# A changed order of layer 0's convolution, and matmuls without use at ten places of layers 1 to 3

## The edit

In layer 0: the convolution's generators get one more step after each of the three output parts; its two banks are kept by all three parts and dropped after the last; the lower rows of `va` are computed by VectorE in `dve_join`, no longer by GpSimd in `pool_join`; the wait for them stands at the head of `pe_conv`, without matmuls before it; the ahead part has one more step between group norm and layer norm, and the six matmuls before the layer norm go; two are put before the transposes of the gates; the banks of `lin` are those that the first `up` matmuls of the next image free. In layers 1 to 3, `spin` issues matmuls without use (128x256 f32) before the waits: per image 7 (group norm of layer 1), 4, 3, 3, 5 and 5 (layer 1), 10 (layer 2, one of the eight blocks), 6 (group norm of layer 3), 8 and 5 (layer 3), 56 in all.

```diff
@@ -384,6 +384,11 @@
...
+def spin(pe, C, ps, n):
+    for _ in range(n):
+        pe.matmul(ps[:, 0:256], C["B36"], C["PH"][:, 0].rearrange("p a b -> p (a b)"), start=True, stop=True)
+
@@ -434,6 +439,7 @@
...
         pe.wait_ge(*free)
+        spin(pe, self.C, ps, {"gn1": 7, "gn2": 0, "gn3": 6}[self.nm])
         pe.wait_ge(*S(D, b, "aggr"))
@@ -672,6 +678,7 @@
...
         yield from self.gn.dve(dve, b, xn, [(f"x_in{b % 2}", b, 2), ("prep0", "all")])
+        yield
         yield from self.dve_layer(dve, b)
@@ -698,7 +707,6 @@
...
             mean.append(ps)
-        self.pe_spin(pe, mean[0], 6)
         pe.wait_ge(*S("gn0_dve", b, "out", 1))
@@ -870,7 +878,8 @@
...
         act.wait_ge(*S("store", "decay", b - 1))
-        act.wait_ge(*S("parts", b - 1, "lower"))
+        act.wait_ge(*S("parts", b - 1, "last"))
+        act.wait_ge(*S("lower", b - 1))
         act.wait_ge(*S("gate_pe", b, "in"))
@@ -939,6 +948,7 @@
...
                 pe.wait_ge(*free)
+                self.pe_spin(pe, gt, 2)
                 pe.wait_ge(*S("gate_dve", b, "a"))
@@ -976,6 +986,7 @@
...
         pool.wait_ge(*S("laid_pe", b - 1, 1, 2))
+        pool.wait_ge(*S("parts", b - 1, "last"))
         pool.memset(self.gs, 0.0).then_inc(*S.mark("zero", "gates", b))
@@ -1280,7 +1291,8 @@
...
         for n in (0, 2, 1):
-            ps, free = B.take(("lin", b, n), ("join_act", b, n))
+            by = ("join_act", b, n)
+            ps, free = B.on(B.at("up", b + 1, len(lin) // 2, len(lin) % 2), ("lin", b, n), by) if b + 1 < self.NB else B.take(("lin", b, n), by)
             pe.wait_ge(*free)
@@ -1323,6 +1335,13 @@
...
             dve.tensor_tensor(inner, r16(B("down", b, n)[:, :]), r16(sl[:, n, :]), AL.add).then_inc(*S.mark("join_dve", b, "y", n))
+            if n == 2:
+                va = self.va[b % 2]
+                for q, (i, j, op) in enumerate(((0, 2, AL.subtract), (1, 2, AL.add), (2, 1, AL.subtract), (3, 1, AL.subtract))):
+                    if q == 0:
+                        dve.wait_ge(*S("join_dve", b, "y", 2))
+                    t = dve.tensor_tensor(va[:, q, 17:34, :], self.ya[:, 17:34, i:i + 31:2], self.ya[:, 17:34, j:j + 31:2], op)
+                t.then_inc(*S.mark("lower", b))
             run(some(self.filter, 4 if n == 2 else 2))
@@ -1346,7 +1365,7 @@
...
         pool.memset(yb, 0.0).then_inc(*S.mark("zero", "pad", b))
-        for key, r0, r1 in (("upper", 0, 17), ("last", 0, 34), ("lower", 17, 34)):
+        for key, r0, r1 in (("upper", 0, 17), ("last", 0, 34)):
             if key == "last":
@@ -1357,9 +1376,7 @@
...
             else:
-                pool.wait_ge(*S("join_dve", b, "y", 0 if key == "upper" else 2))
-                if key == "lower":
-                    pool.wait_ge(*S("parts", b, "last"))
+                pool.wait_ge(*S("join_dve", b, "y", 0))
                 for q, (i, j, op) in enumerate(parts):
@@ -1378,15 +1395,14 @@
...
         pe.wait_ge(*S("prep0", "u", 1, 3))
+        pe.wait_ge(*S("parts", b, "last"))
+        pe.wait_ge(*S("lower", b))
         for n in range(3):
...
             for q, by in enumerate(("first", "y")):
-                ps, free = B.hold(("conv", b, n, q), ("conv_dve", b, n, by))
+                ps, free = B.hold(("conv", b, n, q), ("conv_dve", b, n, by), B.at("conv", b, n - 1, q) if n else None)
                 pe.wait_ge(*free)
                 banks.append(ps)
-            if n == 0:
-                self.pe_spin(pe, banks[0], 6)
-                pe.wait_ge(*S("parts", b, "lower"))
             out = [banks[q in (1, 2)][:, 256 * (q in (2, 3)):256 * (q in (2, 3)) + 256] for q in range(4)]
@@ -1402,8 +1418,9 @@
...
                     yield
-            for q in range(2):
-                B.drop(("conv", b, n, q))
+            yield
+        for q in range(2):
+            B.drop(("conv", b, 2, q))
@@ -1426,13 +1444,14 @@
...
             dve.bn_stats(self.stats[:, n, b, :], self.yo[:, n, :]).then_inc(*S.mark("conv_dve", b, n))
+            yield
...
         S, dst = self.S, self.dram["y"][b]
-        yield from skip(12)
+        yield from skip(13)
         sp.wait_ge(*S("conv_dve", b, 1, "y"))
         sp.dma_start(dst[0:128, :].rearrange("c (h n) -> c h n", h=2), self.yo[:, 0:2, :]).then_inc(*S.landed(f"y_top{b % 2}", b))
-        yield from skip(6)
+        yield from skip(7)
         sp.wait_ge(*S("conv_dve", b, 2, "y"))
@@ -1457,9 +1476,10 @@
...
             run(some(p, 8))
-            run(some(g, 2))
+            run(some(g, 1))
             run(p)
-            weave((scan(b), 24), (g, 12))
+            run(some(g, 1))
+            weave((scan(b), 24), (g, 16))
             if b + 1 < NB:
@@ -1484,8 +1504,8 @@
...
         self.pool_setup(e)
-        self.stages(NB, lambda b: skip(12), lambda b, part: skip(3), lambda b: self.pool_project(e, b), lambda b: self.pool_chunks(e, b),
-                    lambda b, part: skip(8), lambda b: self.pool_join(e, b), lambda b: skip(18))
+        self.stages(NB, lambda b: skip(13), lambda b, part: skip(3), lambda b: self.pool_project(e, b), lambda b: self.pool_chunks(e, b),
+                    lambda b, part: skip(8), lambda b: self.pool_join(e, b), lambda b: skip(21))
@@ -2098,6 +2118,7 @@
...
         pe.wait_ge(*free)
+        spin(pe, C, ps, 4)
         pe.wait_ge(*S("u_act", b, "sq"))
@@ -2108,10 +2129,12 @@
...
         def turns(p):
-            pe.wait_ge(*S("u_act", b, "theta"))
             for h in range(2):
...
                 pe.wait_ge(*free)
+                if p == 0 and h == 0:
+                    spin(pe, C, ps, 3)
+                pe.wait_ge(*S("u_act", b, "theta"))
                 pe.matmul(ps[:, :], C["PH"][64 * h:64 * h + 64, p, h, :], u[64 * h:64 * h + 64, :], start=True, stop=True).then_inc(*S.mark("ph_pe", b, p, h))
@@ -2131,9 +2154,11 @@
...
                 sd, h = k // 2, k % 2
-                pe.wait_ge(*S("sin_act", b, p))
                 two = [B.take(("circ1", b, p, k, hh), ("sq_act", b, 2 * (4 * p + k) + hh)) for hh in range(2)]
                 pe.wait_ge(*two[0][1])
+                if p == 0 and k == 0:
+                    spin(pe, C, two[0][0], 3)
+                pe.wait_ge(*S("sin_act", b, p))
                 pe.wait_ge(*two[1][1])
@@ -2158,10 +2183,12 @@
...
         def rows(side, g):
-            pe.wait_ge(*S("vec_act", b, "qv2"))
             for h in range(2):
...
                 pe.wait_ge(*free)
+                if side and g == 0 and h == 0:
+                    spin(pe, C, ps, 5)
+                pe.wait_ge(*S("vec_act", b, "qv2"))
                 pe.matmul(ps[0:96, :], C["SL"][:, 2 * side + g, :], qv[:, H(h)], start=True, stop=True).then_inc(*S.mark("rows_pe", b, side, g, h))
@@ -2195,6 +2222,10 @@
...
                 r = slice(32 * j, 32 * j + 32)
+                if n == 3:
+                    o, free = B.on(3, ("out1", b, 0), ("att_act", b, "num", 0, 1))
+                    pe.wait_ge(*free)
+                    spin(pe, C, o, 5)
                 ps, free = B.on(n % 3, ("score", b, n), ("p_act", b, n))
@@ -2202,7 +2233,7 @@
...
             p, tb = t // 16, t % 8
-            if tb == 0:
+            if tb == 0 and t:
                 _, free = B.on(3 + t // 8 % 2, ("out1", b, t // 8), ("att_act", b, "num", t // 8, 1))
@@ -2436,6 +2467,8 @@
...
             pe.wait_ge(*free)
+            if c == 3:
+                spin(pe, C, ps, 10)
             pe.wait_ge(*S("weigh", b, c))
@@ -2648,6 +2681,8 @@
...
             pe.wait_ge(*free)
+            if u < 2:
+                spin(pe, P.C, ps, 8 - 3 * u)
             pe.wait_ge(*S("diag", b, J))
```

## What the kernel has to compute

```python
x = x + L0(_gn(x)); x = x + L1(_gn(x)); x = x + L2(_gn(x)); x = x + L3(_gn(x))

# L0: mLSTM block over the 1024 tokens, then a 3x3 convolution, batch norm, leaky ReLU
h = layernorm(seq, ln_w, ln_b)
x_in, z = split(h @ w_up + b_up)                    # 384 each
x_act = silu(causal depthwise conv of 4 taps(x_in) + conv_b)
q, k, v = x_act @ w_q, x_act @ w_k, x_in
i_pre, f_pre = concat(q, k, v) @ w_i + b_i, concat(q, k, v) @ w_f + b_f
hs = mlstm_scan(q, k, v, i_pre, f_pre)              # 12 heads of 32, a scan over tokens
hn = per-head norm(hs) * mh_w + mh_b
x1 = seq + ((hn + skip * x_act) * silu(z)) @ w_down + b_down
x2 = silu(seq @ w_lin + b_lin)
y = conv3x3(x1 + x2, conv2_w) + conv2_b
y = leaky_relu((y - mean(y over batch)) / sqrt(var + 1e-5) * bn_g + bn_b, 0.01)

# L1: 6 heads; 6 angles a token by tanh, two small quantum circuits, Z measurements
theta = pi * tanh((u - mean(u)) / std(u)),  u = tokens @ preproj_w.T + preproj_b
q, k = layernorm(zq @ q_proj_w.T + q_proj_b), layernorm(zk @ k_proj_w.T + k_proj_b)   # 4 wide
out = attn_gate * softmax(-(qn + kn - 2 q k) / tau) @ v       # 1024 x 1024 a head

# L2: deformable 3x3 depthwise convolution: offsets by a convolution, bilinear sampling
# L3: 1x1 to 2*510 channels, 2x2 FFT filter, depthwise 3x3, gelu(x1) * x2, 1x1 back to 192
```

## Baseline

| what | value |
|---|---|
| median of 3 runs | 8942.14 us (8922.89 to 8949.22) |
| profiled execution: time, span | 8917.94 us, 8916.1 us |
| TensorE busy | 7552.5 us (85%) |
| VectorE, ScalarE, GpSimd busy | 5688.6 (64%), 3843.4 (43%), 2242.6 us (25%) |
| 0 to 3000 us (layer 0): TensorE busy, granted clock | 2740.40 us, 0.96 |
| 3525 to 8916 us (layers 1 to 3): TensorE busy, granted clock | 4446.13 us, 0.87 |
| mean of one of layer 0's matmuls without use, 128x256 f32 (line 679) | 434 ns |
| chain of work that ended last: TensorE, VectorE | 38%, 15% of the span |

### Profiler output for the unedited kernel

How to read it: one execution, slowest core, us unless ns; L and a number is a source line. 1 busy time by engine, 2 the same in 40 slices (tenths; PEclk the granted TensorE clock), 3 DMA queues, 4 the chain that set the end, 5 groups by cost and what they waited for, 6 DMA issues and landing times.

```text
span 8916.1 us, 97110 instructions
## 1 busy us (share of the span) xinstructions
PE 7552.5 (85%) x35726; PEld 3579.6 (40%) x35726; DVE 5688.6 (64%) x9661; ACT 3843.4 (43%) x7430; POOL 2242.6 (25%) x1862
## 2 busy tenths in 40 slices
PE   7999999999999975678888888878888888888867
PEld 4555555555555541133333333333333333333333
DVE  5666666656666655366766766766766766666664
ACT  4444445545544432443344354354354344344320
POOL 1222222222222210041241231242142142143152
PEclk9999999999999985788888889989888988888988
DMA  2111111111111120044444444444454354354365
GB/s 63 36 36 36 38 40 47 42 41 41 40 37 36 36 76 28 4 147 120 123 151 126 117 151 128 116 156 134 108 163 132 107 156 140 106 153 147 100 206 148
DMA packets 244217, 849.84 MB, mean 95 GB/s; under 512 B 46412, under 2 KB 49176, under 8 KB 243360
## 3 DMA queue, kind: packets, MB, share of 16 engines
q1 hardware_dynamic: 150272, 388.71, 16.3%
q0 software_dynamic: 92160, 453.06, 15.8%
q10 hardware_dynamic: 1312, 1.87, 0.1%
HBM read 602.10 MB, written 89.68 MB: 78 GB/s over the span
## 4 chain that ended last, share of the span: by engine, by line
PE 38%; DVE 15%; issue 4%; DMA 4%; ACT 4%; SPq 2%; POOL 1%; another core or an unknown queue 0%; DVEq 0%; ACTq 0%; POOLq 0%
PE ps L2212 8%; PE ps L2657 5%; PE ps L2442 4%; DVE arena L1913 4%; PE ps L2201 4%; PE ps L2668 2%; PE ps L2638 2%; DMA arena<-img,arena 2%; PE ps L2328 2%; PE ps L2140 2%; SPq L2691 2%; POOL arena L2475 1%; PE ps L2126 1%; DMA arena<-arena 1%; DVE arena L2372 1%
## 5 line engine op out<-in xcount | busy, mean ns | idle before, releaser
L2475 POOL DMA_INDIRECT arena<-img,arena x1152 | 1390.6, 1207 | 2795.4 <-DMA img<-arena 1809.0
L2372 DVE SCALAR_TENSOR_TENSOR arena<-arena 128x384 f32<-128x384 f32 x1152 | 752.1, 653 | 637.5 <-DMA arena<-img,arena 557.6
L1913 DVE TENSOR_REDUCE arena<-ps 128x2 f32<-128x1024 f32 x768 | 894.8, 1217 | 328.8 <-PE ps L2181 325.9
L2068 ACT ACTIVATE arena<-ps 128x512 f32<-128x512 f32 x1536 | 828.6, 600 | 515.7 <-PE ps L2201 396.2
L2212 PE MATMUL ps<-arena 128*64 128x512 f32 x3072 | 941.4, 699 | 0.0
L2657 PE MATMUL ps<-arena 128*64 128x512 f32 x3072 | 820.3, 660 | 132.1 <-DMA arena<-arena 75.0
L990 POOL TENSOR_TENSOR arena<-arena 128x512 f32<-128x512 f32 x384 | 443.3, 1160 | 1877.6 <-DMA arena<-decay 1877.4
L2442 PE MATMUL ps<-arena 128*96 128x128 f32 x4608 | 626.7, 294 | 84.6 <-DVE arena L2361 69.4
L2442 PEld LDWEIGHTS ps<-arena 128*96 128x96 f32 x4608 | 574.1, 178 | 284.1 <-issue 283.7
L2201 PE MATMUL ps<-arena 32*128 32x512 bf16 x1536 | 423.0, 426 | 188.9 <-issue 113.9
L1125 DVE TENSOR_TENSOR arena<-ps,arena 128x512 f32<-128x512 f32 x384 | 265.5, 691 | 449.8 <-issue 259.4
(11 more groups left out here) (346 smaller groups left out, 12523.4 us busy)
## 6 DMA issues: line engine op xcount, KB each, us to landing
arena<-arena SPq DMA_DIRECT2D x1024, 144.5 KB
arena<-decay SPq DMA_DIRECT2D x384, 256.0 KB, 3.3
img<-arena SPq DMA_DIRECT2D x162, 384.0 KB, 2.7
arena<-img,arena POOLq DMA_INDIRECT x1152
arena<-y SPq DMA_DIRECT2D x16, 768.0 KB, 6.6
arena<-x SPq DMA_DIRECT2D x16, 768.0 KB
out<-arena SPq DMA_DIRECT2D x16, 768.0 KB
arena<-x SPq DMA_DIRECT2D x16, 512.0 KB, 5.2
```

What stands on the lines that cost most here:

```text
L1913: dve.tensor_reduce(out, self.wides[B.at("max", b, g, n, h) // 2].rearrange("p (a b) -> p a b", a=2), AX.X, AL.max).then_inc(*S.mark("max_ ...
L2068: act.activation(self.p[n % 6], B("score", b, n)[:, :], ACT.Exp).then_inc(*S.mark("p_act", b, n))
L2372: dve.scalar_tensor_tensor(gb[:, 0:384], gb[:, 384:768], pp[:, 1, n:n + 1], gb[:, 0:384], AL.mult, AL.add).then_inc(*S.mark("corner_x", b, n))
L2475: pool.indirect_dma_start(self.g[n % 6], None, img, bass.IndirectOffsetOnAxis(ap=ii[:, n:n + 1], axis=0)).then_inc(*S.landed(f"{self.tag}g ...
```

## Forecast, written ahead of the run

TensorE was taken to bound both halves; 130 us from layers 1 to 3 and 48 us from layer 0, together 178 us, turn 8942 into 8764 us. Predicted 8765 us, range 8660 to 8880 us, 8 times in 10.

## Measured

About level: a run takes 0.26% more time than it did.

The changed kernel takes 8939.24 us, the median of 42 runs (8886.22 to 9007.29), and the kernel before 8925.22 us, also of 42 runs (8860.75 to 8971.73). The ratio is 1.0026 with a 95% interval of 1.0013 to 1.0038: slower by a quarter of a per cent, and no gain.

The account below looks back on a forecast made before the run.

Parts of the forecast that it names:

- What bounds the kernel: Both halves: TensorE bounds; a short wait costs its length, then 2 to 5 us at half clock where work is queued.
- Layer 0, "I take 3 us an image, 48 us": Layer 0: less waiting between convolution parts, 4.5 us per image, and fewer matmuls without use gain 3 us an image, 48 us.
- Layers 1 to 3, 130 us: Layers 1 to 3: matmuls without use at ten places per image gain 190 us, less 60 us, so 130 us.
- The faster clock: Layers 1 to 3: filled waits gain 1.2 us a place, 12 us an image, 190 us for 16 images.
- The matmuls that outlast their wait: Layers 1 to 3: matmuls without use running longer than the wait they fill cost 60 us.
- the price: Layers 1 to 3: each matmul without use takes 434 ns, 24 us per image, 389 us in all.
- The way to the other side that was named: Layers 1 to 3: a third of 389 us on the path, nothing won; about 9025 us; slower by over 0.3%: 0.08.

## Looking back

### Why the prediction was wrong

A gain was forecast, 8942 to 8765 us, 130 us of it in layers 1 to 3 and 48 us in layer 0. There was none: 8939.24 us, ratio 1.0026 to the 8925.22 us that the kernel before took beside it.

**The main cause is one step in layer 0's order, which the forecast did not price.** The change puts one more step between an image's group norm and its layer norm. The mean's matmuls then stand right before the transposes of the scan's next chunk. The PSUM bank of those transposes is freed only by a chain that starts with that mean: VectorE subtracts it, ScalarE squares and then takes the chunk's exponentials, VectorE multiplies and empties the bank. A second wait, at the transposes of the chunk after it, hangs in the same way on the layer norm's variance. TensorE waits 3.7 and 4.6 us at these two places in each image, and the granted clock of layer 0 falls from 0.96 to 0.91. That one step added to the kernel before, and nothing else, makes it 2.11% slower (9139.53 us against 8965.67 us); in its trace layer 0 is 190 us longer, 138 us of it matmuls at a lower clock and 52 us more waiting. Taken out of the changed kernel, the step leaves 8740.75 us, 1.97% faster than before.

- **What bounds the kernel: right.** The forecast held that TensorE bounds both halves of the kernel (layer 0, and layers 1 to 3) and that a short wait costs its length and then microseconds at half clock. The changed kernel shows it in its new wait: 3.71 us of waiting, and after it the group of matmuls that takes 1.08 us takes 1.98 us. The Trainium skill, TensorE: Matmul & The Clock Gate, Part 1 (The HAM clock gate), says that the throttled state is the default and that activity releases it; the trace agrees, with 0.91 where the waits are and 0.96 where they are not.
- **Layer 0, "I take 3 us an image, 48 us": the step that failed.** It looked at the waits that the change removes, 3.1 and 1.4 us an image in the convolution, and those did go. Its only allowance was that part of these waits would reappear elsewhere. The shifted step between group norm and layer norm it put at nothing, without a reason: it did not ask what that step would set next to what. With layer 0's part alone the kernel was 0.89% slower, a loss of 79 us for the gain of 48. Without the step the same part wins 1.1%, about 100 us, twice the estimate; with the twelve matmuls without use that it leaves out put back, the kernel was 0.4 to 0.7% slower.
- **Layers 1 to 3, 130 us: right in mechanism, too large.** With the matmuls without use of these layers alone, the kernel was faster by 0.86%, 77 us (57 us between the medians); the traces of all kernels with them are shorter there by 50 us in the mean, the first pair by only 22 us. Two terms stand behind it, here from that pair, from the start of layer 1 on. The faster clock was put at 190 us, and TensorE's other matmuls took 196 us less (4512.0 us before, 4755.8 - 439.7 = 4316.1 us after). The matmuls that outlast their wait were put at 60 us, and that was the mis-sized term: 439.7 us of them took the place of only 266 us of idle time (997.0 to 731.2 us), so 174 us lay on the path. The 196 less the 174 are the 22 us. The means over all traces, five with these matmuls and three without, are 205 us and 156 us. Part of the error is the price: the forecast took 434 ns, the mean of one of the two records that a matmul leaves, for a matmul. One took 0.50 us, 446 us in all and not 389.
- **What would have looked like a hit.** Without the shifted step the kernel takes 8740.75 us, near the forecast 8765 us. That would have been luck in part: layer 0 won about twice its 48 us, and layers 1 to 3 only 50 to 77 us of their 130.
- **How a matmul without use can win and lose.** At the attention's first scores there was a wait of 2.38 us. From the start of the scores' matmuls in front of it to the end of the fifth group of four records behind it, it was 14.7 us before (5142.55 to 5157.28 us) and 10.6 us after (5218.75 to 5229.35 us), as the timeline of the changed kernel shows:

```profile
5218.75 0.60 PE L2232 MATMUL ps<-arena 32*128 32x512 bf16 x3
5219.28 2.43 PE L389 MATMUL ps<-arena 128*128 128x256 f32 x10
5221.73 1.36 PE L2232 MATMUL ps<-arena 32*128 32x512 bf16 x3
5223.02 1.08 PE L2243 MATMUL ps<-arena 128*64 128x512 f32 x4
```

  The useless matmuls fill the wait and the next groups run at 1.08 us. In layer 3's depthwise convolution they were put in front of both halves, though in the same image of the kernel before only the first half waited: 3.55 us, and then 8.21 us for the 24 records of both. In the changed kernel:

```profile
5099.84 3.62 PE L389 MATMUL ps<-arena 128*128 128x256 f32 x16
5103.50 2.80 PE L2692 MATMUL ps<-arena 128*64 128x512 f32 x12
5106.23 2.43 PE L389 MATMUL ps<-arena 128*128 128x256 f32 x10
5108.59 2.80 PE L2692 MATMUL ps<-arena 128*64 128x512 f32 x12
```

  Each half now takes 2.80 us, but the second group of useless matmuls, 2.43 us, has no wait to fill here. From beginning to end it is 11.6 us, against 11.8 us before: all that the clock gave back was spent.
- **The way to the other side that was named** was matmuls that outlast their waits, with a third of their time on the path and nothing won by the clock. That share was about right, 174 of 440 us (40%), but the clock gave back 196 us, and it is not what undid the gain.

That the loss is the step's was shown by adding it and by taking it out. That the two chains need all of their links was read from the timelines of one image, not tested link by link. How layer 0's gain beyond the twelve matmuls divides between the further step after each part of the convolution, the banks kept through all its parts and the work moved to VectorE is open.

### What to carry to other kernels

In a program whose engines meet at fixed steps, moving a step is a change of its own and is priced like one: look at which engine's next work it lands in front of, and follow the bank or buffer that this work needs through every engine's own order. A change of several parts that measures as nothing should be split before it is dropped; here one line per engine hid a gain of 2%. Matmuls without use are best put where the wait is there in every pass and no shorter than they are: here 440 us of them took the place of only 266 us of waiting, and what they bought, 196 us, was the clock of the other work.

### What the runs showed of the hardware that had not been expected

- How long the clock stays down after a wait varies much. After a wait of 3.33 us in the kernel before, the next groups ran at half clock for some 5 us (1989.16 to 1994.7 us); after one of 3.71 us in the changed kernel for some 22 us (1646.20 to 1667.98 us), with TensorE working nearly all that time at half rate (the one other wait in it, before 1648.57 us, was 0.83 us). Stretches of 200 us in the changed kernel's layer 0 have clocks between 0.88 and 0.92, while those of the kernel before lie between 0.94 and 0.97. The first 200 us are left out of both.
- After a new wait most of the price was the clock and not the wait: with the shifted step alone, the same matmuls up to layer 1 took 138 us longer, and TensorE stood idle for only 52 us more.
- Six matmuls without use in front of work that was itself followed by a wait did not cost their time: put back, they left the waits in place, the clock went from 0.91 to 0.94, and the kernel did not become slower (0.9994 against 1.0026 of the kernel before). In the order without those waits the same six, together with six others, cost 0.4 to 0.7%.
